# Value matmuls of the cross attention moved up within each unit

**Trace summary.** The page is one execution under the profiler, slowest core; times in us unless marked ns, Lnnn a source line. Parts: engine busy times, 40 slices in busy tenths (PEclk is TensorE's granted clock), DMA queues, the critical chain, the costliest instruction groups (busy, mean ns, idle before and its releaser), DMA issues. The chain is left out here.

```text
span 3185.1 us, 56836 instructions
## 1 busy us (share of the span) xinstructions
PE 2997.7 (94%) x20536; PEld 2246.0 (71%) x20536; DVE 2364.9 (74%) x5371; ACT 2091.7 (66%) x3973; POOL 475.6 (15%) x388
## 2 busy tenths in 40 slices
PE   7999999789999898799999999999999999999677
PEld 6887888656666677577777777777777777777555
DVE  6444443289999444788888888888888888888688
ACT  2111211189999310699999999999999999999222
POOL 1210121000000000121212112121212121210320
PEclk9999999899999999899999999999999999999887
DMA  5434343499998688321212122121212121210502
GB/s 177 140 119 144 99 143 106 125 227 222 225 221 209 209 254 237 74 67 34 67 34 67 42 59 54 47 64 37 67 34 67 34 67 34 67 41 21 156 1 106
DMA packets 334053, 334.03 MB, mean 105 GB/s; under 512 B 17681, under 2 KB 251857, under 8 KB 333393
## 3 DMA queue, kind: packets, MB, share of 16 engines
q1 hardware_dynamic: 333776, 330.40, 38.6%
HBM read 229.67 MB, written 100.66 MB: 104 GB/s over the span
## 5 line engine op out<-in xcount | busy, mean ns | idle before, releaser
L1202 ACT ACTIVATE d_prob<-d_prob,d_nmax 128x1608 f32<-128x1608 f32 x512 | 835.9, 1633 | 17.9 <-DVE d_nmax L1266 17.9
L1119 PE MATMUL d_T<-d_ident,d_prob 128*128 128x128 f32 x6144 | 838.1, 273 | 1.4 <-ACT d_PT L1213 0.8
L1119 PEld LDWEIGHTS d_T<-d_ident,d_prob 128*128 128x128 f32 x6144 | 733.2, 141 | 57.5 <-issue 11.9
L1213 ACT ACTIVATE d_PT<-d_T 128x512 f32<-128x512 f32 x1024 | 595.5, 593 | 150.3 <-PE d_T L1119 149.1
L1266 DVE CUSTOM_DVE_ANT_0 d_prob<-d_SC,cross_mask 128x804 f32<-128x804 f32 x512 | 508.7, 994 | 217.1 <-PE d_SC L1102 216.7
L1102 PE MATMUL d_SC<-cross_K,d_Q 128*128 128x402 f32 x2048 | 643.1, 395 | 16.0 <-DMA d_x<-x 15.1
L1266 DVE CUSTOM_DVE_ANT_0 d_prob<-d_SC,cross_mask,d_nmax 128x804 f32<-128x804 f32 x512 | 535.6, 1046 | 0.6 <-PE d_SC L1102 0.4
L1102 PEld LDWEIGHTS d_SC<-cross_K,d_Q 128*128 128x128 f32 x2048 | 309.7, 191 | 255.0 <-issue 129.5
L1141 PE MATMUL d_O<-d_PT,d_V 128*32 128x512 f32 x3072 | 408.9, 605 | 0.3 <-ACT d_PT L1219 0.3
L637 ACT ACTIVATE b_prob<-b_prob,b_nmax 128x128 f32<-128x128 f32 (+3 forms) x512 | 283.7, 555 | 136.5 <-DVE b_nmax L691 135.6
L1277 DVE COPY d_PT<-d_T 128x512 f32<-128x512 f32 x512 | 351.0, 686 | 4.8 <-PE d_T L1119 4.8
(11 more groups left out here) (177 smaller groups left out, 3974.7 us busy)
## 6 DMA issues: line engine op xcount, KB each, us to landing
cross_kraw<-in_ctxT SPq DMA_DIRECT2D x128, 201.0 KB, 3.7
a_wraw<-in_wqkvT SPq DMA_DIRECT2D x48, 512.0 KB, 6.1
qk_hi<-a_st_hi SPq DMA_DIRECT2D x64, 256.0 KB, 2.4
qk_lo<-a_st_lo SPq DMA_DIRECT2D x64, 256.0 KB, 2.3
b_Q<-qk_hi SPq DMA_DIRECT2D x64, 256.0 KB, 5.1
b_Q<-qk_lo SPq DMA_DIRECT2D x64, 256.0 KB, 6.5
b_K<-qk_hi SPq DMA_DIRECT2D x64, 256.0 KB, 7.9
b_K<-qk_lo SPq DMA_DIRECT2D x64, 256.0 KB, 8.6
```

The lines of the kernel that those rows point to most:

```text
L1119: last = nc.tensor.transpose(T[:, b, c * P:(c + 1) * P], prob[:, n % RING, (4 * g + c) * P:(4 * g + c + 1) * P], ident[:, :])
L1202: nc.scalar.activation(prob[:, n % RING, :], prob[:, n % RING, :], ACT.Exp, bias=nmax[:, s, 1, n:n + 1], scale=-1.0, accum_out=rsum[:, s, ...
L1213: nc.scalar.activation(PT[:, qt % 2, 4 * g:4 * g + 4, j * P:(j + 1) * P], T[:, slot_of(use), :].rearrange("p (c t) -> p c t", t=P), ACT.Co ...
```

**Starting point.**

- median of three runs: 3181.34 us (3180.45 to 3185.06)
- profiled execution: 3186.83 us, span 3185.1 us
- TensorE busy: 2997.7 us (94%)
- VectorE busy: 2364.9 us (74%)
- ScalarE busy: 2091.7 us (66%)
- transposes of probabilities in stage_d, L1119: 6144, 838.1 us
- score matmuls, L1102: 2048, 643.1 us
- value matmuls, L1141: 3072 records, 408.9 us

**Reference program.**

```python
# q: 4 x 512 x (8 groups x 4 heads x 32); k = v = ctx: 4 x 1601 x (8 groups x 32)
xq = q.reshape(b, s, N_KV_HEADS, N_REP, HEAD_DIM)
xk = k.reshape(b, t, N_KV_HEADS, HEAD_DIM)
xv = v.reshape(b, t, N_KV_HEADS, HEAD_DIM)
scores = jnp.einsum('bsgrd,btgd->bgrst', xq, xk) / math.sqrt(HEAD_DIM)
scores = scores + mask
probs = jax.nn.softmax(scores.astype(jnp.float32), axis=-1).astype(q.dtype)
out = jnp.einsum('bgrst,btgd->bsgrd', probs, xv)
```

**Modification.** The value step r of the tile before is issued directly behind the scores of half 0, ahead of the unit's transposes, and the steps move by one unit: none in unit 0, step 0 in unit 1, step 1 in unit 2, steps 2 and 3 in unit 3. ScalarE, VectorE, the buffers and all waits stay as they are.

```diff
+    VALUES_AT = ((), (0,), (1,), (2, 3))
...
+            def ahead_of(it, n, s, half):
+                if n + AHEAD < NB:
+                    scores(it, n + AHEAD, s, half)
+                elif it < last_it:
+                    scores(it + 1, n + AHEAD - NB, 1 - s, half)
+
             def body(it, s):
                 for n in range(NB):
                     qt, j = n // R, n % R
-                    ahead = n + AHEAD
-                    for half in range(2):
-                        if ahead < NB:
-                            scores(it, ahead, s, half)
-                        elif not (isinstance(it, int) and it == last_it):
-                            scores(it + 1, ahead - NB, 1 - s, half)
-                        if half == 0:
-                            transposes(it, n, 0)
-                            transposes(it, n, 1)
+                    prev = (it, qt - 1, s) if qt else (it - 1, QT - 1, 1 - s)
+                    none = it == 0 and qt == 0
+                    ahead_of(it, n, s, 0)
+                    if not none:
+                        for r in VALUES_AT[j]:
+                            values(*prev, r)
+                    transposes(it, n, 0)
+                    transposes(it, n, 1)
+                    ahead_of(it, n, s, 1)
                     transposes(it, n, 2)
-
-                    prev = (it, qt - 1, s) if qt else (it - 1, QT - 1, 1 - s)
-                    none = isinstance(it, int) and it == 0 and qt == 0
-                    if not none and j < 3:
-                        values(*prev, j)
-                        if j == 2:
-                            values(*prev, 3)
                     if j == R - 1:
                         last_chunk(it, qt)
```

**Predicted.** The prediction took TensorE to bound the cross attention. To 3181 us it added 32 us of waiting in unit 0, less a little for doubt about the neighbours: 3210 us, likely between 3172 and 3234.

**Outcome.** Run time went up by 0.92%.

The changed kernel takes 3209.26 us (median of four runs, 3208.64 to 3219.36) against 3181.91 us (median of four), so 27 us slower. The ratio of the runs (their means, not their medians) is 1.0092, interval 1.0071 to 1.0113, so the loss is clear of the noise; by it, it is 29 us.

The account below looks back on a forecast made before the run.

Parts of the forecast that it names:

- The forecast wait: Unit 0, without its value block: TensorE waits for VectorE's minima before unit 1's scores, 0.25 x 128 = 32 us.
- when they were forecast: Unit 0: the minima's accumulator is read out 2.70 us after the output transposes start, as in the kernel before.
- four transposes were taken to hold it for 0.44 us: Unit 0, third transpose group: TensorE reaches the next scores 0.44 us later, 2.49 us after the output transposes.
- The 0.04 us allowed for the semaphore's way: Unit 0's wait: 0.21 us from the trace distances, estimated at 0.25 with the semaphore's way.
- a tenth to spare: Cross attention: ScalarE and VectorE have a tenth or more to spare, TensorE is busy 299.91 of 300 us.
- the changes of neighbours cancel: Value blocks in their new place: changes at the neighbouring instructions cancel, so no saving enters the sum.
- counter-case: Blocks between scores and transposes hold TensorE 0.15 us less: 58 us gained, 32 lost, 3155 us; faster by over 0.2%: 0.17.
- only 3 us had been taken off: Whole sum: 3181 + 32 less a little, for the doubt whether the neighbours' changes cancel, giving 3210 us.
- nothing is lost later: Units 1 and 2: delays after short unit 0 are caught up, as TensorE again needs over 3 us there.

**Why the time came out at 3209 us.**

**The main cause.** TensorE issues in a fixed order. Before, a block at the end of a unit stood directly ahead of the next unit's scores of half 0; the change puts it directly behind them, so it swaps the two and shifts the block into the next unit at once. With no block left between the scores of half 0 of unit 0 and those of unit 1, TensorE reached the latter before VectorE had taken the minima that free their PSUM bank, and stood for 0.15 to 0.45 us in every query tile, 0.33 on average of 45 tiles; 0.33 us in 128 tiles is 42 us. Taking 0.46 us of other VectorE work (a reciprocal and a product) out from ahead of those minima, and changing nothing else, brought the changed kernel from 3209.26 to 3167.08 us; the same edit left the kernel before the change as it was (ratio 1.0003). The wait cost 42 us, the new order by itself gave back about 17 (without the wait, 3167.08 stood against 3184.2 for the kernel before on the same chip, a ratio of 0.9944), and 42 less 17 is 25 of the measured 27. The rest is less than the spread of the runs.

**The forecast wait was the right one, and its size was too small.** The prediction had TensorE wait for these minima in each unit 0, 0.25 us x 128 = 32 us. The trace shows the wait there, 0.33 us on average and 42 us in all. The minima came when they were forecast, 2.70 us behind the output transposes. TensorE came earlier: four transposes were taken to hold it for 0.44 us, which holds ahead of more transposes, but ahead of scores it is 0.36. The trace of the kernel before already had this step, from output transposes to scores:

```profile
1708.74 0.60 PE L1155 MATMUL d_T<-d_ident,d_osb 128*128 128x128 f32 x4
1709.10 0.61 PE L1102 MATMUL d_SC<-cross_K,d_Q 128*128 128x402 f32 x2
```

So TensorE is there 2.42 us behind the output transposes and not the forecast 2.49, and the common tile waits 0.35 us. The 0.04 us allowed for the semaphore's way was close in these tiles: the load of the weights starts 0.05 to 0.06 us behind the end of the read-out. In the last tile of each iteration it is 0.12 (1703.67 to 1703.79) and the wait 0.42 to 0.45. In the first tile the transposes of unit 0 start 0.17 us late anyway (both kernels have that), which leaves a wait of 0.15 (unit 0 takes 2.41 us from scores to scores, 2.26 without the wait). The prediction also gave ScalarE a tenth to spare, where 273.12 busy us of 300 leave 9%; nothing in its sum hung on that.

**The step that failed is that the changes of neighbours cancel.** The prediction took it that a block costs TensorE the same between scores and transposes as between transposes and scores, and put that term at nothing. It is not nothing: a unit with one block takes 3.19 us from scores to scores after the change and 3.24 before. From transposes to block to scores it was 0.53 and 0.99 us, now scores to block to transposes is 0.54 and 0.99, the eight transposes behind take 0.85 instead of 0.79, and the scores follow the transposes after 0.36 directly. The block itself holds TensorE no shorter; what is saved is at the steps around it, 0.05 us in all. Three blocks save 0.15 us a query tile, 19 us in 128. The prediction's counter-case, by which the new place saves time, was right in direction: it had the saving at 0.15 us a block, and it was a third of that. The two errors, 10 us too little wait and 19 us of saving left out (for which only 3 us had been taken off), partly cancel: with both put right the sum is 3181 + 42 - 19 = 3204 us. That the predicted 3210 us met 3209.26 so closely is luck; one should trust the sign and the wait more than the last digits.

**That nothing is lost later held.** The prediction had the delays after unit 0 caught up in units 1 and 2, and the trace shows no wait of TensorE there. This hangs on the block's standing right behind the scores of half 0: with the blocks of units 1 and 2 at the unit's end the scores of half 1 in unit 1 waited as well, 0.29 us more on average, and the kernel took 3261.81 us.

**The fixed order let one late answer hold everything.** The waiting scores held the value block behind them, though its operands had long been there (the last of them, the transposes of the last 72 keys, were out of PSUM at 1701.80): it starts at 1704.36, 0.54 us after the scores at 1703.82, and with no wait that distance is 0.54 too. The Trainium skill, page "TensorE: Matmul & The Clock Gate", section "The mechanism" (Part 3), says that matmuls start and end strictly in the order of the program. By that rule only a reordering in the program could have filled the gap; the trace agrees in so far as no matmul passes the waiting scores in the 0.78 us from 1703.04 to 1703.82.

**What to carry to other kernels.**

On an engine that is full and issues in order, a long independent block is also cover for the answers of the other engines. Before moving it, list for each engine that answers (here VectorE's minima and ScalarE's evictions) which distance the block stretches, and check the shortest distance that is left against that engine's longest stretch of work, the once-a-tile work such as a finish included. Measure the distances from start to start, ahead of the very kind of matmul that will follow: four transposes held TensorE 0.44 us ahead of transposes and 0.36 ahead of scores. If a wait does appear, look first for work ahead of the answer that nobody needs yet: moving 0.46 us of it turned a loss of 27 us into a gain of about 17.

**What the runs showed of the hardware.**

A value block with 32-column weights lengthens the step ahead of it, in either place: behind four transposes it starts after 0.53 us, where more transposes start after 0.44, and behind scores after 0.54, where transposes start after 0.45 to 0.48. Its first weight load comes after TensorE's load path has been idle 0.17 us behind transposes (before) and 0.26 to 0.27 us behind scores (after), and behind the last weight load of a block with one step the path is idle for 0.84 us until the next full-width load. The Trainium skill, page "TensorEngine Tiling (Array Packing)", section "Key Properties", says that a change of the tiling mode drains TensorE. Both traces agree in so far as the longer steps and the idle load path stay with the block in either place; the drain was not measured by itself.

From the end of VectorE's read-out to the waiting scores' weight load 0.05 to 0.06 us passed in three tiles of four, and 0.12 in the last tile of an iteration. There the scores are the first of the next iteration, for which the program waits for two more semaphores; whether these cost the 0.07 us was not tested.

With the same instructions, but each value block nearly a unit earlier in TensorE's order, the kernel took 3.5% longer (3294.26 us): the transposes of unit 3 then ran ahead of ScalarE's evictions and waited about 1 us a query tile for a PSUM bank and for the copied output.
